# z of a graph attention layer by seven block products instead of eight, rows normalised in x's place

## The diff under test

M and a group's x' are each seen as 2 x 2 blocks of 256 x 256, and z's four blocks are made of seven block products in place of eight. The seven left operands are blocks of M or sums of them and are made once (`m_split`; `LEFT` names them). Four right operands are sums of x's blocks (`t_raw`), made for each group by four VectorE subtractions, four ScalarE copies and four GpSimd subtractions (`t_split`). A block product is 12 matmuls with 256 moving columns. Products 1, 6, 7 and 4 add up in PSUM bank 0, and ScalarE keeps three of its stages in SBUF (`keep`); VectorE adds product 2, 5 or 3 to what was kept (`add_up`), and the results are split into zT by ScalarE with VectorE or GpSimd. TensorE's order in a step becomes products 2, 1, 5, 6, two attention tiles, 7, two attention tiles, 4, 3, then v's tile 0, the logits and v's tiles 1 to 3. The residual, the statistics and the normalisation are done in `x_sb` and `y` is gone; a row load waits for the store of the slot that it fills. ScalarE normalises behind the copies of the four T sums. The work before the first group is reordered and has M's sums in addition.

```diff
-        m_split = sb("m_split", [P, C, 2, D], F32R)
+
+        m_split = sb("m_split", [P, 7, H, 2, W], F32R)
         xT = sb("xT", [P, 2, C, 2, ROWS], F32R)
         zT = sb("zT", [P, C, 2, ROWS], F32R)
+
+        t_raw = sb("t_raw", [P, 4, H, W])
+        t_split = sb("t_split", [P, 4, H, 2, W], F32R)
+
+        parts = sb("parts", [P, 6, D])
...
-        y = sb("y", [P, 2, R, D])
 
         w_raw = x_sb[:, 1]
-        wk_quads = y[:, 0].rearrange("p r (s f) -> p (r s) f", f=P)
-        wq_raw = y[:, 1]
+        wq_raw = x_sb[:, 0]
+
+        wk_quads = t_raw[:].rearrange("p i k n -> p (i k n)").rearrange("p (k f) -> p k f", f=P)
+        t_first = x_sb[:, 0].rearrange("p i (k n) -> p i k n", n=W)
+        wk_turned_chunk = [parts[:, j].rearrange("p (b n) -> p b n", n=P) for j in range(4)]
+        m_sums = parts[:, 4:6].rearrange("p a d -> p (a d)").rearrange("p (i n) -> p i n", n=W)
...
+        Z_ORDER = (2, 1, 5, 6, 7, 4, 3)
+        FIRST_Z_ORDER = (1, 2, 6, 5, 7, 4, 3)
+        LEFT = {1: 0, 2: 1, 4: 2, 5: 3, 6: 4, 7: 5, 3: 6}
+        RIGHT_SUM = {5: 0, 6: 1, 7: 2, 4: 3}
+        Z_BANK = {1: 0, 6: 0, 7: 0, 4: 0, 2: 1, 5: 2, 3: 2}
+        V_BANK = (1, 0, 2, 3)
+        FIRST_V_BANK = (3, 0, 2, 3)
+
+        def z_place(k, g, first):
+
+            return 7 * g + (FIRST_Z_ORDER if first else Z_ORDER).index(k) + 1
+
+        def z_block(s, J, n):
+
+            return zT[:, J * H:(J + 1) * H, s, n * W:(n + 1) * W]
+
+        def two_rows(flat):
+            return flat.rearrange("p (j n) -> p j n", n=W)
 
...
             def store(g, slot):
                 sp.wait_ge(normalised, R * (g + 1))
-                sp.dma_start(out_rows[g], y[:, slot]).then_inc(stored[slot], 16)
+                sp.dma_start(out_rows[g], x_sb[:, slot]).then_inc(stored[slot], 16)
...
+                if first:
+                    sp.wait_ge(t_low, 4)
+                elif slot == 1:
                     sp.wait_ge(w_low, H)
                     sp.wait_ge(w_low_pool, C - H)
+                sp.wait_ge(stored[slot], 16 * (half + 1))
                 sp.dma_start(x_sb[:, slot], x_rows[g]).then_inc(x_loaded[slot], 16)
...
-            def split_product(bank, stationary, moving, chunks=range(C)):
+            def split_product(bank, stationary, moving, chunks=range(C), starts=True, last=C - 1, goes_on=False):
 
                 for c in chunks:
                     for s, t in ((HIGH, HIGH), (HIGH, LOW), (LOW, HIGH)):
                         mm = nc.tensor.matmul(bank, stationary(c, s), moving(c, t),
-                                              start=(c == 0 and s == t), stop=(c == C - 1 and s == LOW))
+                                              start=(starts and c == 0 and s == t), stop=(c == last and s == LOW),
+                                              skip_group_check=goes_on)
                 return mm
 
-            def z_chunk(slot, i):
-                split_product(product[i][:], lambda c, s: m_split[:, c, s, i * P:(i + 1) * P],
-                              lambda c, s: xT[:, slot, c, s, :]).then_inc(z_ready, 1)
-
-            def v_tile(slot, r):
-                split_product(product[r][:], lambda c, s: xT[:, slot, c, s, r * P:(r + 1) * P],
+            def right(k, slot, kk, t):
+                if k in RIGHT_SUM:
+                    return t_split[:, RIGHT_SUM[k], kk, t, :]
+                c = kk if k == 1 else H + kk
+                n = 1 if k == 3 else 0
+                return xT[:, slot, c, t, n * W:(n + 1) * W]
+
+            def z_product(g, slot, k):
+
+
+                if k in RIGHT_SUM:
+                    pe.wait_ge(t_low, 4 * g + RIGHT_SUM[k] + 1)
+                for j in range(H):
+                    mm = split_product(product[Z_BANK[k]][:, j * W:(j + 1) * W],
+                                       lambda c, s: m_split[:, LEFT[k], c, s, j * P:(j + 1) * P],
+                                       lambda c, s: right(k, slot, c, s), chunks=range(H), starts=k in (1, 2, 5) and j == 0,
+                                       last=H - 1, goes_on=True)
+                mm.then_inc(z_done, 1)
+
+            def v_tile(slot, r, banks=V_BANK):
+                split_product(product[banks[r]][:], lambda c, s: xT[:, slot, c, s, r * P:(r + 1) * P],
                               lambda c, s: w_split[:, c, s, :]).then_inc(v_ready, 1)
 
             def logits_of(g, slot):
-                pe.wait_ge(z_low, C * g + C)
-
+                pe.wait_ge(z_low, 2 * g + 2)
+                pe.wait_ge(z_low_pool, 2 * g + 2)
 
...
+            def first_z():
+
+                def v_half(h):
+                    if h == 0:
+                        pe.wait_ge(v_low, R - 1)
+                    return split_product(product[FIRST_V_BANK[0]][:], lambda c, s: xT[:, 0, c, s, 0:P],
+                                         lambda c, s: w_split[:, c, s, :], chunks=range(h * H, (h + 1) * H))
+
+
+                pe.wait_ge(v_low, R - 1)
+                pe.wait_ge(m_low, 3)
+                z_product(0, 0, 1)
+                pe.wait_ge(m_low, 4)
+                z_product(0, 0, 2)
+                v_half(0)
+                pe.wait_ge(m_sums_low, 2)
+                pe.wait_ge(z_kept, 1)
+                z_product(0, 0, 6)
+                z_product(0, 0, 5)
+                pe.wait_ge(z_kept, 2)
+                z_product(0, 0, 7)
+                v_half(1).then_inc(v_ready, 1)
+                pe.wait_ge(z_kept, 3)
+                z_product(0, 0, 4)
+                pe.wait_ge(z_added, 2)
+                z_product(0, 0, 3)
+
             def step(g, half, slot, first=False, last=False):
-                if not first:
-                    pe.wait_ge(turned_low, halves_before(g) + 2)
-                for i in range(C):
-                    if not first:
-                        pe.wait_ge(v_low, R * g - R + i + 1)
-                    elif i > 0:
-                        pe.wait_ge(v_low, i)
-                    if first and i == 0:
-                        for c in range(C):
-                            pe.wait_ge(m_low, c + 1)
-                            mm = split_product(product[0][:], lambda c, s: m_split[:, c, s, 0:P],
-                                               lambda c, s: xT[:, 0, c, s, :], chunks=[c])
-                        mm.then_inc(z_ready, 1)
-                    else:
-                        z_chunk(slot, i)
-                    if not first and i in (1, 2):
-                        attend(g - 1, 2 * i - 2)
-                        attend(g - 1, 2 * i - 1)
+                if first:
+                    first_z()
+                    logits_of(g, slot)
+                    pe.wait_ge(v_low, R)
+                    return
+                pe.wait_ge(turned_low, halves_before(g) + 2)
+
+                pe.wait_ge(v_low, R * g - R + 1)
+                z_product(g, slot, 2)
+                pe.wait_ge(v_low, R * g - R + 2)
+                z_product(g, slot, 1)
+                pe.wait_ge(v_low, R * g - R + 3)
+                z_product(g, slot, 5)
+                pe.wait_ge(z_kept, 3 * g + 1)
+                z_product(g, slot, 6)
+                for r in (0, 1):
+                    attend(g - 1, r)
+                pe.wait_ge(z_kept, 3 * g + 2)
+                z_product(g, slot, 7)
+                for r in (2, 3):
+                    attend(g - 1, r)
+                pe.wait_ge(z_kept, 3 * g + 3)
+                z_product(g, slot, 4)
+                pe.wait_ge(z_added, 3 * g + 2)
+                z_product(g, slot, 3)
                 if last:
                     end_of(g, slot)
                     return
-                for r in range(1 if first else R):
-                    pe.wait_ge(z_low, C * g + r + 1)
-                    v_tile(slot, r)
-                    if r == 0:
-                        logits_of(g, slot)
-                if first:
-                    pe.wait_ge(v_low, R)
+                pe.wait_ge(z_added, 3 * g + 1)
+                v_tile(slot, 0)
+                logits_of(g, slot)
+
+                v_tile(slot, 1)
+                v_tile(slot, 2)
+                v_tile(slot, 3)
 
...
+            def keep_m(k):
+
+                act.wait_ge(m_ready, 2 * k + 1)
+                act.wait_ge(wk_low, k + 1)
+                nc.scalar.copy(parts[:, 2 * k], m_banks[k]).then_inc(m_kept, 1)
+
+            def m_sums_part(k):
+                act.wait_ge(m_added, 4 * k + 4)
+                nc.scalar.copy(m_split[:, 3:7, k, HIGH, :], m_sums).then_inc(m_sums_high, 1)
+
+            def keep(g, i, k, first=False):
+
+                act.wait_ge(z_done, z_place(k, g, first))
+                nc.scalar.copy(parts[:, i], product[0][:]).then_inc(z_kept, 1)
+
+            def added_part(g, i, J, n):
+
+                act.wait_ge(z_added, 3 * g + i + 1)
+                nc.scalar.copy(z_block(HIGH, J, n), two_rows(parts[:, 3 + i])).then_inc(z_high, 1)
+
+            def z21_part(g, first=False):
+                act.wait_ge(z_done, z_place(4, g, first))
```

(242 more changed lines are left out.)

72 lines of the change are left out of this document (38 added, 34 removed).

## The computation

```python
def layer(x, adj, weight, wq, wk):
    output = einsum('bni,io->bno', x, weight)
    q = einsum('bni,io->bno', x, wq)
    k = einsum('bni,io->bno', x, wk)
    alpha = einsum('bno,bmo->bnm', q, k)
    alpha = maximum(alpha, 0.0) * (adj != 0)
    alpha = softmax(alpha, axis=1)
    return layernorm(x + einsum('bnm,bmo->bno', alpha, output))   # over the features, eps 1e-5
```

## Baseline

| | |
|---|---|
| time, median of 3 runs | 485.13 us (484.9 to 485.81) |
| profiled execution: its time, its span | 484.58 us, 482.6 us |
| granted TensorE clock, mean of the span | 0.995 |
| busy: PE, PEld, DVE, ACT, POOL | 98%, 83%, 62%, 38%, 22% |
| DMA over the span | 55.70 MB, mean 115 GB/s |
| ACT copy of 128x512 (L424) and 128x1024 (L400), mean | 587 ns, 1054 ns |
| DVE operation on 128x512 (L551, L571), mean | 682 ns, 677 ns |
| DVE transpose of half of a group's columns (L512), mean | 1231 ns |
| ACT normalising a tile (L435), mean; four in a row | 805 ns; 2.93 us |
| POOL subtraction of 128x1024 (L775), mean | 2405 ns |

### Its profile

The page is one execution under the profiler, slowest core; times in us unless marked ns, Lnnn a source line. Parts: engine busy times, 40 slices in busy tenths (PEclk is TensorE's granted clock), DMA queues, the critical chain, the costliest instruction groups (busy, mean ns, idle before and its releaser), DMA issues.

```text
span 482.6 us, 6645 instructions
## 1 busy us (share of the span) xinstructions
PE 472.7 (98%) x2335; PEld 399.8 (83%) x2335; DVE 299.2 (62%) x572; ACT 181.5 (38%) x291; POOL 104.5 (22%) x116
## 2 busy tenths in 40 slices
PE   7999999999999999999999999999999999999994
PEld 5888788888888888888888888888888888888884
DVE  5563856658565665756566575656757565675656
ACT  4433343333433333343333434343343434334142
POOL 2103130503113050311305031130503113050013
PEclk9999999999999999999999999999999999999998
DMA  8997019090551808145190814519082450905022
GB/s 248 218 222 175 10 59 205 0 226 36 128 132 56 205 0 199 62 128 133 43 218 0 208 53 119 142 41 220 0 185 76 120 141 28 233 0 174 0 89 87
DMA packets 70873, 55.70 MB, mean 115 GB/s; under 512 B 18640, under 2 KB 53456, under 8 KB 70864
## 3 DMA queue, kind: packets, MB, share of 16 engines
q1 hardware_dynamic: 69712, 54.67, 44.9%
q10 hardware_dynamic: 1152, 0.92, 0.7%
HBM read 38.80 MB, written 16.78 MB: 115 GB/s over the span
## 4 chain that ended last, share of the span: by engine, by line
PE 94%; DVE 3%; ACT 1%; ACTq 1%; issue 1%; POOL 0%; POOLq 0%; DVEq 0%
PE product L250 70%; PE raw_logits L269 9%; PE attended L303 9%; PE raw_logits L271 3%; PE raw_logits L250 1%; PE attended L250 1%; DVE zT L529 0%; ACTq L165 0%; ACTq L159 0%; DVE xT L524 0%; PE attended L288 0%; ACT L404 0%; ACT xT L404 0%; DVE w_split L551 0%; DVE blocks L647 0%
## 5 line engine op out<-in xcount | busy, mean ns | idle before, releaser
L250 PE MATMUL product<-w_split,xT 128*128 128x512 f32 (+1 forms) x780 | 182.1, 388 | 0.9 <-DVE xT L524 0.9
L250 PE MATMUL product<-xT,m_split 128*128 128x512 f32 x768 | 181.7, 389 | 0.0
L250 PEld LDWEIGHTS product<-w_split,xT 128*128 128x128 f32 x780 | 143.7, 188 | 30.8 <-DVE xT L524 1.3
L250 PEld LDWEIGHTS product<-xT,m_split 128*128 128x128 f32 x768 | 144.1, 188 | 29.9
L775 POOL TENSOR_TENSOR xT<-halfT,xT 128x1024 fp32r<-128x1024 f32 x30 | 72.2, 2405 | 301.7 <-ACT xT L400 301.7
L551 DVE TENSOR_TENSOR v<-product,v 128x512 fp32r<-128x512 f32 x63 | 43.4, 689 | 91.0 <-ACT v L428 90.5
L424 ACT CAST zT<-product 128x512 fp32r<-128x512 f32 x64 | 37.5, 587 | 136.7 <-PE product L250 136.6
L551 DVE TENSOR_TENSOR zT<-product,zT 128x512 fp32r<-128x512 f32 x64 | 43.7, 682 | 61.6 <-ACT zT L424 61.5
L435 ACT ACTIVATE y<-y,shift,rstd 128x512 f32<-128x512 f32 x63 | 46.5, 805 | 47.0 <-POOL shift L793 47.0
L428 ACT CAST v<-product 128x512 fp32r<-128x512 f32 x63 | 36.6, 582 | 67.7 <-PE product L250 67.7
L269 PE MATMUL raw_logits<-xT,zT 128*128 128x256 f32 x256 | 60.1, 332 | 0.1
(11 more groups left out here) (64 smaller groups left out, 182.1 us busy)
## 6 DMA issues: line engine op xcount, KB each, us to landing
x_sb<-in_x SPq DMA_DIRECT2D x16, 1024.0 KB, 8.6
x_quads<-in_x SPq DMA_DIRECT2D x60, 256.0 KB, 6.3
out<-y SPq DMA_DIRECT2D x15, 1024.0 KB, 5.4
adj_sb<-in_adj SPq DMA_DIRECT2D x8, 256.0 KB, 4.5
y<-in_L_gnn_wk SPq DMA_DIRECT2D x16, 64.0 KB, 4.7
y<-in_L_gnn_wq SPq DMA_DIRECT2D x2, 512.0 KB, 6.1
out<-y SPq DMA_DIRECT2D x4, 256.0 KB, 2.0
x_sb<-in_L_gnn_weight ACTq DMA_DIRECT2D x4, 128.0 KB, 3.7
```

Source lines behind the costliest of these rows:

```text
L250: mm = nc.tensor.matmul(bank, stationary(c, s), moving(c, t), start=(c == 0 and s == t), stop=(c == C - 1 and s == LOW))
```

## Expected

TensorE, busy 98% of the span, was taken as the bound, with a ring through the other engines against the saving: 485.1 + 21 - 2.4 + 3 = 507, taken down slightly to 505 us, range 486 to 513.

## Timing with the edit

The kernel now needs 17.1% more time.

The changed kernel takes 570.43 us (median of 4 runs, 564.61 to 575.92) against 485.01 us before (484.63 to 485.81). The ratio is 1.171, 95% interval 1.166 to 1.1759; it is taken over fast runs alone, which leaves out the longest, 575.92 us, as that is 2% above the shortest. The profiled execution is this longest one, with a span of 574.2 us, so its steps are a little longer than those of the median run.

What follows compares the result with a forecast made beforehand.

Steps and rivals of the forecast that it cites:

- the ring: Waits through the other engines, from store through column loads, product 7 and normalisation to the next store: +21 us in all.
- The saving of the seven products: z on TensorE falls from 10.9 to 10.1 us a group: 0.8 us, 12.8 us in all sixteen groups.
- late columns: The next group's column loads, queued behind the store, land about 5.7 us into z instead of 2 us.
- the wait before product 7: On TensorE in a step, product 7 could start at 7.1 us and starts at 9.5 us.
- the store 4 us later: With normalisation behind the T splits, the store goes out about 8.1 us after v's tile, instead of 4.1.
- The length of the ring: 9.6 + 3.8 + 8.4 + 8.1 = 29.9 us a step, 1.6 us more than before, in about 13 groups.
- transpose to product 7: Transpose 1.2, its copy 1.05, copy of z11 0.6, keeping of product 6 0.6: with handovers 3.8 us.
- product 7 to the end of v's first tile: TensorE's part of the ring, from product 7 to the end of v's tile: 8.4 us.
- end of v's tile to the store: Copy and wait 0.9, low part 0.7, four sums 2.8, last split 0.6, normalising 2.9: about 8.1 us.
- store to the transpose: Column loads queue behind the store and land about 6.2 us after the last is issued: some 9.6 us.
- A stall of 2.4 us: TensorE's wait in a step: product 7 could start at 7.1 us and starts at 9.5 us.
- The start: Before the first groups, sums of M and a later softmax of group 0 cost about 3 us.

## Review

### Why the prediction was wrong: the ring was there, the clock in it was not

**The main cause of the measured outcome.** In each of the thirteen middle steps TensorE stands still for 3.1 to 4.4 us before product 7 (the fifth of z's seven block products in its order), because a ring of waits (normalisation, store, column loads behind the store in SyncE's queue, transpose, ScalarE's copies, the last of which keeps in SBUF what product 6 left in the bank that product 7 adds to, product 7, v's first tile, normalisation) is longer than TensorE's own work, and the stall takes TensorE's clock down, which makes the ring longer still. A step grows from 28.24 to 33.90 us. With only the store moved behind the column loads the kernel took 491.69 us instead of 570.43, with steps of 27.50 us; with only ScalarE's normalisation moved ahead of its copies of the T sums it took 502.28 us.

**The saving of the seven products: right.** The prediction counted 0.227 us for a matmul over 512 columns and 0.120 us over 256, so 10.1 instead of 10.9 us for z. Once nothing held TensorE up, a step took 27.50 us against 28.24: 0.74 us saved, 0.8 foretold. Seven eighths of the columns cost 93% of the time.

**The ring, its members and its place: right.** Foretold were late columns, the wait before product 7, the store 4 us later. The trace has VectorE idle for the columns (69.8 us in all, 13 times) and TensorE idle for the copy of product 6 (47.9 us in the thirteen steps).

**The length of the ring: this step failed.** It was put at 29.9 us, 1.6 more than a step before, and was 33.7, because the clock behind the stall was counted at full. By its legs in one step:

| leg | predicted | measured |
|---|---|---|
| transpose to product 7 | 3.8 us | 3.45 us |
| product 7 to the end of v's first tile | 8.4 us | 11.07 us |
| end of v's tile to the store | 8.1 us | 8.75 us |
| store to the transpose | 9.6 us | 10.46 us |

The large one is the clock. The leg on TensorE was counted at full speed, but the granted clock was 0.50 for 5.5 us behind the stall. Over thirteen steps its 2.7 us come to about 35 us, of the 53 by which the steps grew more than foretold (73.6 us against 21). When fourteen unused matmuls filled the stall, the clock stayed at 1.00, the leg took 8.5 us, almost the 8.4 of the prediction, and the kernel got 25 us faster with more work. The Trainium skill describes this in "TensorE: Matmul & The Clock Gate", section "HAM oscillation — how this bites in real kernels": a kernel whose every tile waits for a DMA has its clock throttled again and again and starts each tile cold. The trace agrees: over the 2 to 3 us behind the stall the granted clock was 0.50 in twelve of the thirteen steps and 0.62 in the other. A stall of 2.4 us was predicted, and no row of the kernel before had a stall of that size in its steps, so the prediction had no row for its price; but a stall that long should have carried an extra price with a chance of its own, and a far wider upper end than 513 us.

**The two small legs.** The last of VectorE's four T sums took 1.78 us instead of 0.69, and the small mask operation behind it 1.39 us instead of 0.26, each begun while GpSimd was splitting the earlier T sums; that put ScalarE's last T copy, and with it the normalisation, 1.1 us back. With the normalisation first, GpSimd's splits started later, the four sums took 0.68 to 0.72 us each and the mask operation 0.29 us. The Trainium skill, "SBUF — State Buffer", section "Who interferes with whom", says that a VectorE instruction with two inputs in SBUF contends with a GpSimd instruction that reads SBUF; the trace agrees, 1.78 against 0.69 us, and VectorE's reductions from PSUM at the same time are not slower (1.37 us for the pair, 1.40 before). The way from the store to the transpose was taken from the median landing time of a column load, 6.2 us; the transpose needs all four, and the last took 6.6 us. That is about half of this leg's 0.86 us; the rest is not settled.

**The start: this term was far off.** About 3 us were foretold for M's sums and the later softmax of group 0; the start lost 12.9 us and step 1 another 4.25. TensorE waited 3.9 us for a chunk of wk behind the T sums of group 0 and ran on at half clock (5.49 us for twelve matmuls over 512 columns, 2.72 at full), waited 0.7 us twice around M's sums and 2.2 us for the last part of z before the logits, and in step 1 for 3.0 us ahead of product 6, with the slow clock behind it. With the store moved behind the column loads and, in addition, the T sums moved behind wk's splits, the wait moved behind M's products (7.8 us), and the time stayed at 491.93 us against 491.69. Both waits end on VectorE, so its work in the start is likely what is too long; no run shows which part of it costs how much.

**What is left of the change without the ring.** With the store moved behind the column loads it is 491.69 us against 485.15 on the same chip, 1.4% more. In the profiled executions, 8.1 us apart, thirteen steps give 9.6 us, and the start, step 1 and the end take about 18 (12.6 + 4.3 + 0.8). So the change did not win even with the stall gone.

### What to carry to other kernels

An engine that is busy 98% of the time is the bound only as long as every ring through the other engines stays shorter than its step: before adding work to the others, follow the ring from load to store and back, and look at what stands behind what in each in-order list, DMA queue included. A load that does not depend on a store should not stand behind it. If the sum says that TensorE will stall for some microseconds in every step, count what follows the stall at half clock, too, as it was here behind stalls of 3.0 to 4.4 us.

### What the runs showed of the hardware

- Stalls of TensorE of 4.04 and 2.99 us inside otherwise dense work were followed by a granted clock of 0.50; stalls of 0.65, 1.12 and 1.71 us were followed by a granted clock of 1.00 (product 7 took 1.53 us from start to start behind the first two, and 2.72 behind the one of 4.04 us).
- The changed kernel, with a stall in every step, varied from 564.61 to 575.92 us from run to run (mean clock 0.934 to 0.912); with the stall filled the range was 544.08 to 545.9 us.
- GpSimd's subtraction of 128x512 took 1.53 us on average for the T sums and 1.29 us for z, where its 128x1024 took 2.39 us, and VectorE's subtraction on SBUF alone went from 0.69 to 1.78 us beside it.
